# A six-stage Perceiver kernel: cross start, gqa's batch edge, a merged gated and relu stage, and gated attention's order

## The chip, the cores and the metric

The kernel runs on one core of a Trainium2 chip. The metric is the device time of one execution in microseconds; a kernel's time is the median of its runs.

## The reference, cut to what matters

x has 8 batches of 64 rows by 256. Six residual stages follow each other, each fed by a layer norm of x:

```python
x = x + xattn0(layernorm(x), ctx)   # 16 heads of 16, image and text keys (257 + 1344), softmax
x = x + attn0(layernorm(x))         # 16 heads of 128, 4 kv heads, per-head layernorm, rope, causal, gate
x = x + ffn0(layernorm(x))          # 8 experts, relu(x @ w[e] + b[e]), mean of the top 2 by gate logits
x = x + xattn1(layernorm(x), ctx)   # gqa: 16 heads of 128 over 4 kv heads, 1601 + 64 keys, rms norm, rope
x = x + attn1(layernorm(x))         # rotary attention of 16 heads of 16
x = x + ffn1(layernorm(x))          # 8 gelu experts and a shared one
```

attn0 is `out = softmax(q k^T / sqrt(128), causal) v * sigmoid(gate)`, then `out @ w_o.T`, where q and k are layer-normed by head with a weight and a bias and then rotated.

## The kernel before

Each engine has an instruction stream of its own, written out by hand. The streams wait for each other on semaphores wrapped in `Signal` (`at(t)` is the count after tile or batch t). Each stage is one `nc.Block()`. At its end its semaphores are cleared, and the next stage begins on all engines. No scheduler decides an order: an instruction stands where the code puts it.

**context_attention** (cross, 8 batches, 0 to about 594 us). SyncE issues all loads (L370 to L385): x, both key weights, ctxT of batch 0, then 11 small weights that share one semaphore `loaded`. VectorE fills the rows of `k_stack` that carry the peaks by four wide casts (L801, 16 partitions). Before its first matmul (L642) TensorE waits for all 15 loads, these casts and VectorE's small set-up (`ident_low`, L810). Keys come in chunks (`K.ident` turns; k_stack is filled through DRAM), and at chunk step j == 2 TensorE projects the queries, at j == 4 it turns them. ScalarE's first work is the norm's logarithm (L130), behind the wait for the same loads.

**gated_attention** (4 tiles of 128 rows, 600 to 804 us). For a tile TensorE turns the normed rows (L140), projects five units of q and k and one of v (L1829, ten and two chunk matmuls into two banks), the four gate groups (L1840), turns the 20 normed heads (L1852), multiplies scores (L1866), turns probabilities (L2133), weighs values (L1883) and projects out (L1897). ScalarE copies banks out (L1740, L1747), makes gates (L1762), scales turned heads (L1771). VectorE takes head statistics, normalises (L1956), multiplies by cosines and subtracts (L1965, L1971); GpSimd multiplies by sines and adds (L1723, L1726). `finish` (L1997) adds the residual, `copy_rows` copies the turned rows of the tile after next. `PairSoftmax` (L2092 to L2133) has VectorE, GpSimd and ScalarE between scores and turns.

**relu_experts** (4 tiles, 810 to 899 us). Its loads begin with the stage: TensorE turns x, multiplies gate logits (L2707, L2708), then four pairs of experts, each of two chunk matmuls in float32 (L2712) and a bias row against ones in float32 (L2714); ScalarE does relu with the weight of the expert (L2697), VectorE ranks the logits (L2600 to L2730), sums the experts (L2734) and adds the residual (L2739). The engines' loops are `Fori`. On ScalarE's queue the weights of the next stage (`GqaWeights.load`) are issued here.

**context_gqa** (8 batches, 903 to 2002 us). A batch has 2 query units and 16 key units, each a projection into one of three banks (L1349, L1359). ScalarE squares the bank (L1250), VectorE multiplies by cosine and sine (L1527, L1534), TensorE sums squares (L1375, L1378), GpSimd adds and multiplies (L1193, L1203). Between units the values are projected (L1387) by the table `VALUES_BY_UNIT` and copied by ScalarE (L1255). Then 32 trial steps in bf16 (L1409) find each query's peak; they begin after the last by_sin product (L1534). Scores (L1423), subtraction (L1557), exp (L1324) and weighing (L1436) follow in float32. At a batch's end TensorE already projects both query units of the next batch, turns the heads (L1466) and projects out (L1472); ScalarE copies the odd heads (L1334), VectorE adds the even heads and the residual (L1584, L1587).

The last stages (rotary and gelu, 2002 to 2170 us) are not changed.

The wait and the place of the values that the change touches in gqa:

```python
    VALUES_BY_UNIT = {1: 0, 5: 1, 9: 2, 13: 3}
...
                    pe.wait_ge(by_sin_done.sem, by_sin_done.at(b, UNITS))
                    pe.wait_ge(log_done.sem, log_done.at(b, GROUPS - 1))
                    for step in range(STEPS):
```

## Time and profile before

| what | us |
|---|---|
| runs | 2179.23, 2177.95, 2161.49 (median 2177.95) |
| profiled execution, its time | 2172.14 |
| span of that execution | 2170.4 |
| TensorE busy in it | 1825.8 (84%) |
| VectorE, ScalarE, GpSimd busy | 1277.3, 895.0, 562.2 |

The span runs from the first to the last instruction of the profiled execution, and its own time is 1.7 us longer. Busy shares are means over six stages that differ, so what a change is worth is read stage by stage. The granted clock is the share of TensorE's full clock: 1.00 is 2.4 GHz, 0.50 is 1.2 GHz. In a timeline row x counts the instructions merged into it.

### The profile page before, as it was taken

The numbers are of one execution on the slowest core, as the hardware profiler recorded it, in microseconds if no ns is written. First come the engines' busy times: TensorE is split into PE (matmuls) and PEld (weight loads), VectorE is DVE, ScalarE is ACT, GpSimd is POOL, SyncE is SP. The second block draws the span as 40 slices with busy tenths as digits, with TensorE's granted clock in tenths as the row PEclk, the third lists the DMA queues.
The fourth block names the chain that finished last, engine by engine and source line by source line (L and its number), as shares of the span: only waits on it lengthen the run. The fifth ranks groups of instructions, "written<-read, shape, count | busy, mean of one in ns | idle before, by whom it ended". The sixth has DMA issues, their size and how long they took to land. (4 is left out here: it accounts for less than half of the span.)

```text
span 2170.4 us, 38297 instructions
## 1 busy us (share of the span) xinstructions
PE 1825.8 (84%) x14008; PEld 1208.0 (56%) x14016; DVE 1277.3 (59%) x2463; ACT 895.0 (41%) x1488; POOL 562.2 (26%) x548
## 2 busy tenths in 40 slices
PE   4887897889548857689999999999999999998466
PEld 2454554555436642347749477493865848567244
DVE  7466554665146742486574764748657486662574
ACT  3444663556323422245252542525325263351123
POOL 6133321333023330051150602406024060420110
PEclk9999999999778986789999998999989999997578
DMA  3676366754520004121020200202012020100200
GB/s 124 160 187 150 111 138 163 177 139 115 128 90 9 6 16 172 50 64 47 20 67 27 83 30 29 71 13 83 30 35 78 5 78 30 53 29 3 63 16 25
DMA packets 92034, 158.00 MB, mean 73 GB/s; under 512 B 12167, under 2 KB 83221, under 8 KB 91157
## 3 DMA queue, kind: packets, MB, share of 16 engines
q1 hardware_dynamic: 58550, 103.66, 14.6%
q10 hardware_dynamic: 33376, 52.79, 11.1%
q8 instruction: 81, 1.33, 0.3%
q14 instruction: 27, 0.22, 0.0%
HBM read 133.39 MB, written 23.04 MB: 72 GB/s over the span
## 5 line engine op out<-in xcount | busy, mean ns | idle before, releaser
L1557 DVE TENSOR_TENSOR gqa_work<-gqa_big_ps,gqa_work 128x512 f32<-128x512 f32 x224 | 152.4, 689 | 135.0 <-PE gqa_big_ps L1423 118.8
L1436 PEld LDWEIGHTS gqa_pv_ps<-gqa_v,gqa_work 128*128 128x128 f32 (+1 forms) x1792 | 215.1, 191 | 9.0 <-issue 3.5
L1436 PE MATMUL gqa_pv_ps<-gqa_v,gqa_work 128*128 128x129 f32 (+1 forms) x1792 | 218.0, 275 | 0.0
L1423 PE MATMUL gqa_big_ps<-gqa_q,gqa_k 128*128 128x256 f32 (+1 forms) x896 | 213.0, 381 | 0.0
L1324 ACT ACTIVATE gqa_work<-gqa_work 128x1024 f32<-128x1024 f32 x112 | 118.4, 1057 | 227.3 <-DVE gqa_work L1557 227.3
L1387 PE MATMUL gqa_pv_ps<-gqa_weights_wv,gqa_weights_ctxT 128*128 128x512 f32 x416 | 207.7, 624 | 0.0
L1359 PE MATMUL gqa_big_ps<-gqa_weights_ctxT,gqa_weights_wk 128*128 128x416 f32 (+1 forms) x512 | 195.9, 525 | 7.6 <-DVE gqa_by_sin L1534 7.6
L1534 DVE SCALAR_TENSOR_TENSOR gqa_by_sin<-gqa_big_ps,gqa_norm_w,gqa_sin 64x416 f32<-64x416 f32 (+2 forms) x288 | 190.5, 662 | 6.7
L1193 POOL TENSOR_TENSOR gqa_q<-gqa_q,gqa_by_sin 128x512 f32<-128x512 f32 x16 | 20.3, 1272 | 622.1 <-DVE gqa_by_sin L1534 622.1
L1423 PEld LDWEIGHTS gqa_big_ps<-gqa_q,gqa_k 128*128 128x128 f32 (+1 forms) x896 | 155.2, 183 | 32.1 <-DVE gqa_work L1557 6.9
L1540 DVE TENSOR_REDUCE gqa_peaks<-gqa_big_ps 128x1 f32<-128x416 f32 (+1 forms) x256 | 134.1, 583 | 45.9 <-PE gqa_big_ps L1409 45.9
L1359 PEld LDWEIGHTS gqa_big_ps<-gqa_weights_ctxT,gqa_weights_wk 128*128 128x128 f32 x512 | 92.7, 190 | 111.2 <-issue 69.9
L1193 POOL TENSOR_TENSOR gqa_k<-gqa_k,gqa_by_sin 128x416 f32<-128x416 f32 (+1 forms) x128 | 127.3, 995 | 80.9 <-DVE gqa_by_sin L1534 77.4
L1203 POOL TENSOR_TENSOR gqa_k<-gqa_k,gqa_work 128x416 f32<-128x416 f32 (+1 forms) x128 | 134.4, 1070 | 8.2 <-DMA gqa_work<-gqa_rstd_rows 8.2
L1250 ACT ACTIVATE gqa_square<-gqa_big_ps 128x416 f32<-128x416 f32 (+2 forms) x144 | 75.1, 527 | 123.3 <-PE gqa_big_ps L1359 46.6
L1387 PEld LDWEIGHTS gqa_pv_ps<-gqa_weights_wv,gqa_weights_ctxT 128*128 128x128 f32 x416 | 82.1, 199 | 71.6 <-issue 65.7
L469 POOL TENSOR_TENSOR cross_k_square<-cross_k_square 128x448 f32<-128x448 f32 (+1 forms) x32 | 33.1, 1034 | 337.9 <-ACT cross_k_square L529 337.9
L592 ACT COPY cross_v<-cross_kv_ps 128x256 f32<-128x256 f32 (+1 forms) x112 | 40.1, 373 | 161.5 <-PE cross_kv_ps L686 117.2
L605 ACT ACTIVATE cross_prob<-cross_big_ps,cross_key_bias 128x1024 f32<-128x1024 f32 (+1 forms) x88 | 96.2, 1109 | 22.2 <-PE cross_big_ps L742 21.2
L742 PE MATMUL cross_big_ps<-cross_q_stack,cross_k_stack 128*128 128x64 bf16 (+2 forms) x1792 | 75.0, 198 | 31.8 <-issue 18.8
L1527 DVE SCALAR_TENSOR_TENSOR gqa_k<-gqa_big_ps,gqa_norm_w,gqa_cos 128x416 f32<-128x416 f32 (+1 forms) x128 | 83.3, 651 | 30.5 <-ACT gqa_square L1250 26.8
L1349 PE MATMUL gqa_big_ps<-gqa_xnT,gqa_weights_wq 128*128 128x64 f32 x576 | 97.2, 349 | 0.4 <-DVE gqa_xnT L126 0.4
(414 smaller groups left out, 3272.7 us busy)
## 6 DMA issues: line engine op xcount, KB each, us to landing
cross_k_stack<-cross_k_spread ACTq DMA_DIRECT2D x32, 672.0 KB, 14.1
gqa_work<-gqa_rstd_rows SPq DMA_DIRECT2D x24, 832.0 KB, 4.9
cross_k_stack<-cross_k_spread ACTq DMA_DIRECT2D x32, 528.8 KB, 9.8
gqa_weights_ctxT<-in_ctxT SPq DMA_DIRECT2D x7, 1601.0 KB, 6.7
cross_k_spread<-cross_k_parts SPq DMA_DIRECT2D x24, 448.0 KB, 6.5
cross_k_spread<-cross_k_parts SPq DMA_DIRECT2D x24, 352.5 KB, 2.9
gqa_pos<-in_pos SPq DMA_DIRECT2D x10, 800.5 KB, 4.1
gqa_work<-gqa_rstd_rows SPq DMA_DIRECT2D x8, 834.0 KB, 4.2
```

What stands on the lines that cost most here:

```text
L605: a.activation(prob[0:n, j % 2, :, :], big_ps[0:n, both:both + 2, :].rearrange("p c (g k) -> p (c g) k", g=4), ACT.Exp, bias=bias).then_in ...
L1193: g.tensor_tensor(exact, exact, view(by_sin[:, u % 2, :]), ALU.add).then_inc(summed.sem, 1)
L1203: g.tensor_tensor(exact, exact, view(reciprocal_root(u)), ALU.mult).then_inc(rope_done.sem, 1)
L1324: a.activation(now, now, ACT.Exp).then_inc(prob_done.sem, 1)
L1349: mm = pe.matmul(big_ps[:, u % 3, h * SEQ:(h + 1) * SEQ], wq[:, m, head * D:(head + 1) * D], N.xnT[:, m, :], start=(m == 0), stop=(m == CH ...
L1359: mm = pe.matmul(big_ps[:, u % 3, 0:hi - lo], wk[:, m, g * D:(g + 1) * D], ctxT[:, m, lo:hi], start=(m == 0), stop=(m == CH - 1))
L1387: mm = pe.matmul(value_bank(j)[0:n, :], ctxT[:, m, lo:lo + n], wv[:, m, :], start=(m == 0), stop=(m == CH - 1))
L1423: mm = pe.matmul(bank[:, g % 2 * 256:g % 2 * 256 + 256], k_sb[:, g, lo:lo + n], q_sb[:, 4 * g:4 * g + 4, :], start=(g % 2 == 0), stop=(g % ...
L1436: mm = pe.matmul(pv_ps[:, i // 3, i % 3 * 129:i % 3 * 129 + 129], prob[0:n, j % SLOTS, i, :], v_sb[0:n, j, i // 2, :], start=(j == 0 and i ...
L1534: last = v.scalar_tensor_tensor(view(by_sin[:, u % 2, :])[dst], raw[src], norm_w[src, which:which + 1], table(sin[src, :]), ALU.mult, ALU. ...
L1540: v.tensor_reduce(peaks[:, c, i:i + 1], big_ps[:, step % 4, 0:COLS[c][1] - COLS[c][0]], AX.X, ALU.max).then_inc(peak_done.sem, 1)
L1557: v.tensor_tensor(prob[0:n, j % SLOTS, 4 * half:4 * half + 4, :].rearrange("p i k -> p (i k)"), big_ps[0:n, 2 * (j % 2) + half, :], peak_r ...
```

## The change

1. **Cross start.** The loads are split over three semaphores and reordered: keys' weights first, then queries', then the rest, the residual last. TensorE waits for the keys' alone, for the others at j == 2 and j == 4. VectorE fills the even heads of the stack, ScalarE the odd ones.
2. **gqa.** The squares and rotations of the two query units of batch b + 1 stand at the end of batch b, ahead of the wait for the output projection. The fourth values projection moves from unit 13 to unit 17, the last, and its copy behind ScalarE's unit loop.
3. **One stage for gated attention and the relu experts.** The class `ReluExperts` runs in gated attention's Block. Its loads are issued there; tile 0's norm, turn, logits and choice happen during gated's tile 3. Its outputs use gated's banks, its loops are unrolled, x rows of all tiles stay in SBUF, y is double. The bias row is one bf16 matmul of its three split parts (`SplitRow`) per pair. gqa's weights share the memory of the gated weights, and are issued on ScalarE's queue behind the norm of expert tile 1. Both sets of semaphores are cleared after the Block.
4. **Gated order.** Tile 0's heads are turned ahead of its gates, ScalarE's scaling and VectorE's rotation likewise; units 0 and 1 of the next tile are projected ahead of scores; `finish(t - 1)` and `copy_rows(t + 1)` run inside the rotation of tile t.

```diff
-        LOADS = 15
-        loaded = S.dma("loaded", per=LOADS)
+        keys_loaded = S.dma("keys_loaded", per=6)
+        queries_loaded = S.dma("queries_loaded", per=3)
+        rest_loaded = S.dma("rest_loaded", per=6)
         pair_row_set = S.sig("pair_row_set", per=3)
-        stack_set = S.sig("stack_set", per=4)
+        stack_set_even = S.sig("stack_set_even", per=2)
+        stack_set_odd = S.sig("stack_set_odd", per=2)
...
+        def fill_stack(copy, eng, parity_of_head, done):
+
+            eng.wait_ge(pair_row_set.sem, pair_row_set.at(0, 3))
+            for kind, lo, n in ((IMG_VER, 0, IMG), (TXT_VER, IMG, TXT)):
+                copy(k_stack[PEAK_ROWS, parity_of_head:H:2, lo:lo + n],
+                     pair_row[:, kind, :].unsqueeze(2).broadcast_to([16, PAIRS, n])).then_inc(done.sem, 1)
...
-                pe.wait_ge(loaded.sem, loaded.at(0, LOADS))
-                pe.wait_ge(v_setup.sem, v_setup.at(0, 4))
-                pe.wait_ge(stack_set.sem, stack_set.at(0, 4))
-                pe.wait_ge(ones_set.sem, ones_set.at(0, 3))
+                pe.wait_ge(keys_loaded.sem, keys_loaded.at(0, 6))
...
                     if j == 4:
+                        if isinstance(b, int):
+                            pe.wait_ge(v_setup.sem, v_setup.at(0, 3))
+                            pe.wait_ge(ones_set.sem, ones_set.at(0, 3))
+                            pe.wait_ge(stack_set_even.sem, stack_set_even.at(0, 2))
+                            pe.wait_ge(stack_set_odd.sem, stack_set_odd.at(0, 2))
+                            pe.wait_ge(rest_loaded.sem, rest_loaded.at(0, 6))
...
+        flat = early.wqk[:, :, :].rearrange("p c n -> p (c n)")
+        self.wq = flat[:, 0:CH * H * D].rearrange("p (c n) -> p c n", c=CH)
+        self.wk = flat[:, CH * H * D:CH * (H + KV) * D].rearrange("p (c n) -> p c n", c=CH)
+        self.wv = early.wv
...
-    VALUES_BY_UNIT = {1: 0, 5: 1, 9: 2, 13: 3}
+    VALUES_BY_UNIT = {1: 0, 5: 1, 9: 2, 17: 3}
...
                             power(4)
-                            copy_values(3)
                         if u >= 16:
                             low_copy(Q_UNITS + KV + u - 16)
+                    copy_values(3)
...
+                    for u in range(Q_UNITS):
+                        squares(b + 1, u)
                     a.wait_ge(out_done.sem, out_done.at(b))
                     a.copy(odd_heads[:, :], misc_ps[SEQ:P, 256:512]).then_inc(odd_heads_done.sem, 1)
...
                     last.then_inc(attn_done.sem, 1)
+                    for u in range(Q_UNITS):
+                        rotate(b + 1, u)
                     v.wait_ge(out_done.sem, out_done.at(b))
...
+        experts = ReluExperts(nc, ctx, A, K, x_out, last_out,
+                              turn_ps=turn_ps[:, 0, 0:DIM].rearrange("p (c k) -> p c k", c=CH), logit_ps=turn_ps[:, 1, 0:8],
+                              out_ps=[score_ps[:, 0, :], score_ps[:, 1, :], probT_ps[:, 0, :], probT_ps[:, 1, :]],
+                              act_out=raw[:, 0:4, :].rearrange("p a (b d) -> p (a b) d", b=2))
...
                 copy_values(0)
                 head_power(0)
+                a.wait_ge(small_loaded.sem, small_loaded.at(0, 12))
+                scale_heads(0)
                 N.scalar(a, 1)
                 make_gates(0)
-                scale_heads(0)
                 for t in range(TILES):
                     if t + 1 < TILES:
                         for n in range(2):
...
                         copy_values(t + 1)
                         head_power(t + 1)
+                    else:
+                        experts.power(a, 0)
                     soft.copy_turned(a, t)
                     if t + 2 < TILES:
                         N.scalar(a, t + 2)
                     if t + 1 < TILES:
                         make_gates(t + 1)
                         scale_heads(t + 1)
+                experts.power(a, 1)
+                ahead.load(a)
+                a.wait_ge(out_done.sem, out_done.at(TILES - 1))
+                ahead.load_out(a)
+                for t in range(TILES):
+                    experts.scalar(a, t)
 
...
+                turn_heads(0)
                 project_gates(0)
                 turn_rows(1)
-                turn_heads(0)
+                project(1, range(2))
                 scores(0)
                 for t in range(TILES):
                     if t + 1 < TILES:
-                        project(t + 1)
+                        project(t + 1, range(2, UNITS + 1))
+                    else:
+                        experts.turn(pe, 0)
                     soft.tensor(pe, t, K.ident)
                     if t + 1 < TILES:
                         project_gates(t + 1)
+                    else:
+                        experts.weigh_experts(pe, 0)
                     weigh(t)
                     if t + 1 < TILES:
                         turn_heads(t + 1)
                     project_out(t)
                     if t + 2 < TILES:
                         turn_rows(t + 2)
+                        project(t + 2, range(2))
                     if t + 1 < TILES:
                         scores(t + 1)
+                for t in range(TILES):
+                    experts.tensor(pe, t)
 
...
+                        if n == UNITS - 2 and t > 0:
+                            finish(t - 1)
+                            if t + 1 < TILES:
+                                copy_rows(t + 1)
...
                 N.statistics(v, 1)
+                rotate(0)
                 N.normalise(v, 1)
                 copy_rows(1)
-                rotate(0)
                 for t in range(TILES):
                     soft.peaks(v, t)
...
                         normalise_heads(t + 1)
+                    else:
+                        experts.normalise(v, 0)
+                        experts.copy_turned(v, 0)
+                        experts.statistics(v, 1)
                     apply_gates(t)
                     if t + 2 < TILES:
                         N.normalise(v, t + 2)
                     if t + 1 < TILES:
                         rotate(t + 1)
-                    finish(t)
-                    if t + 2 < TILES:
-                        copy_rows(t + 2)
+                    else:
+                        experts.choose(v, 0)
+                        finish(t)
+                for t in range(TILES):
+                    experts.vector(v, t)
         S.clear()
...
+    def vector(self, v, t):
+        if t + 1 < TILES:
+            if t > 0:
+                self.statistics(v, t + 1)
+            self.normalise(v, t + 1)
+            self.copy_turned(v, t + 1)
+            self.choose(v, t + 1)
+        self.mix(v, t)
...
+    def run_pair(self, pe, t, pair):
+        if t > 0:
+            pe.wait_ge(self.relu_done.sem, self.relu_done.at(t - 1, 2 * pair + 2))
+        for c in range(CH):
+            pe.matmul(self.out_ps[pair], self.xnT[:, t % 2, c, :], self.expert_w[:, 2 * pair:2 * pair + 2, c, :],
+                      start=(c == 0), stop=False)
+        self.bias.add(pe, self.out_ps[pair], 2 * pair * DIM, (2 * pair + 2) * DIM).then_inc(self.expert_done.sem, 1)
...
+        def first_four(x, y):
+
+            with ExitStack() as stages:
+                early = GatedWeights(nc, stages, A)
+                context_attention(nc, K, x[0], x[1], A, early)
+                later = GqaWeights(nc, stages, A, early)
+                gated_and_relu(nc, K, by_tile(x[1]), by_tile(x[2]), by_tile(x[3]), A, early, later)
+                context_gqa(nc, K, x[3], y, A, later)
+                later.S.clear()
```

TensorE, from the first rows turned in gated attention on (`gated_xn` are normed rows, `gated_raw` heads, `gated_rope` rotated heads). Before:

```order
L140 MATMUL gated_proj_ps<-const_ident,gated_xn 128x128 x2
L1829 MATMUL gated_proj_ps<-gated_weights_wqk,gated_xnT 128x512 x10
L1829 MATMUL gated_proj_ps<-gated_weights_wv,gated_xnT 128x512 x2
L1840 MATMUL gated_proj_ps<-gated_xnT,gated_wg 128x128 x32
L140 MATMUL gated_proj_ps<-const_ident,gated_xn 128x128 x2
L1852 MATMUL gated_turn_ps<-const_ident,gated_raw 128x128 x20
L1866 MATMUL gated_score_ps<-gated_rope 64x64 x64
L1829 MATMUL gated_proj_ps<-gated_weights_wqk,gated_xnT 128x512 x10
L1829 MATMUL gated_proj_ps<-gated_weights_wv,gated_xnT 128x512 x2
L2133 MATMUL gated_probT_ps<-const_ident,gated_prob 128x128 x8
```

After:

```order
L140 MATMUL gated_proj_ps<-const_ident,gated_xn 128x128 x2
L1880 MATMUL gated_proj_ps<-gated_weights_wqk,gated_xnT 128x512 x10
L1880 MATMUL gated_proj_ps<-gated_weights_wv,gated_xnT 128x512 x2
L1903 MATMUL gated_turn_ps<-const_ident,gated_raw 128x128 x20
L1891 MATMUL gated_proj_ps<-gated_xnT,gated_wg 128x128 x32
L140 MATMUL gated_proj_ps<-const_ident,gated_xn 128x128 x2
L1880 MATMUL gated_proj_ps<-gated_weights_wqk,gated_xnT 128x512 x4
L1917 MATMUL gated_score_ps<-gated_rope 64x64 x64
L1880 MATMUL gated_proj_ps<-gated_weights_wqk,gated_xnT 128x512 x6
L1880 MATMUL gated_proj_ps<-gated_weights_wv,gated_xnT 128x512 x2
L2206 MATMUL gated_probT_ps<-const_ident,gated_prob 128x128 x8
```

The head turns moved ahead of the 32 gate matmuls, and of the ten q and k matmuls of the next tile four stand ahead of the 64 score matmuls of this row.

TensorE, from the last tile's values to the first expert pairs (`relu_ffn_xn` are the experts' normed rows). Before:

```order
L1883 MATMUL gated_score_ps<-gated_probT,gated_v 128x2x64 x8
L1883 MATMUL gated_probT_ps<-gated_probT,gated_v 128x2x64 x8
L1897 MATMUL gated_proj_ps<-gated_wo,gated_gated 128x256 x16
L1688 UNCONDITIONAL_BRANCH
L2700 UNCONDITIONAL_BRANCH
L140 MATMUL relu_ffn_turn_ps<-const_ident,relu_ffn_xn 128x128 x2
L2704 UNCONDITIONAL_BRANCH
L2704 ISA
L2707 MATMUL relu_ffn_logit_ps<-relu_ffn_gate_w,relu_ffn_xnT 128x8 x2
L2708 MATMUL relu_ffn_logit_ps<-relu_ffn_gate_b,const_ones 128x8
L2709 ISA
L2712 MATMUL relu_ffn_out_ps<-relu_ffn_expert_w,relu_ffn_xnT 128x512 x2
L2714 MATMUL relu_ffn_out_ps<-relu_ffn_expert_b,const_ones 128x512
```

After:

```order
L1917 MATMUL gated_score_ps<-gated_rope 64x64 x64
L2868 MATMUL gated_turn_ps<-const_ident,relu_ffn_xn 128x128 x2
L2206 MATMUL gated_probT_ps<-const_ident,gated_prob 128x128 x8
L2878 MATMUL gated_turn_ps<-relu_ffn_gate_w,relu_ffn_xnT 128x8 x2
L2879 MATMUL gated_turn_ps<-relu_ffn_gate_b,const_ones 128x8
L1934 MATMUL gated_score_ps<-gated_probT,gated_v 128x2x64 x8
L1934 MATMUL gated_probT_ps<-gated_probT,gated_v 128x2x64 x8
L1948 MATMUL gated_proj_ps<-gqa_weights_wo,gated_gated 128x256 x16
L2885 MATMUL gated_score_ps<-relu_ffn_expert_w,relu_ffn_xnT 128x512 x2
L2947 MATMUL gated_score_ps<-relu_ffn_bias_row,relu_ffn_bias_ones 128x512
L2885 MATMUL gated_score_ps<-relu_ffn_expert_w,relu_ffn_xnT 128x512 x2
L2947 MATMUL gated_score_ps<-relu_ffn_bias_row,relu_ffn_bias_ones 128x512
```

The turn and logits of expert tile 0 stand among gated's last tile, no branch of a new Block lies between, and the bias row is a bf16 `bias_row` matmul into gated's own banks.

VectorE, the end of a batch of gqa (`gqa_work` holds the attention here, `gqa_misc_ps` the output projection). Before:

```order
L1573 RECIPROCAL gqa_inv<-gqa_pv_ps 128x3 x2
L1573 RECIPROCAL gqa_inv<-gqa_pv_ps 128x2
L1578 TENSOR_SCALAR gqa_work<-gqa_pv_ps,gqa_inv 128x128 x8
L1582 ISA
L1583 REGISTER_ALU
L1584 TENSOR_TENSOR gqa_even_heads<-gqa_misc_ps,gqa_residual 64x256
L1587 TENSOR_TENSOR gqa_y<-gqa_even_heads,gqa_odd_heads 64x256
L1522 REGISTER_ALU
L1522 COMPARE_AND_BRANCH
```

After:

```order
L1598 RECIPROCAL gqa_inv<-gqa_pv_ps 128x2
L1603 TENSOR_SCALAR gqa_work<-gqa_pv_ps,gqa_inv 128x128 x8
L1545 ISA
L1547 SCALAR_TENSOR_TENSOR gqa_q<-gqa_big_ps,gqa_norm_w,gqa_cos 128x512
L1554 SCALAR_TENSOR_TENSOR gqa_by_sin<-gqa_big_ps,gqa_norm_w,gqa_sin 64x512 x2
L1545 REGISTER_ALU
L1547 SCALAR_TENSOR_TENSOR gqa_q<-gqa_big_ps,gqa_norm_w,gqa_cos 128x512
L1554 SCALAR_TENSOR_TENSOR gqa_by_sin<-gqa_big_ps,gqa_norm_w,gqa_sin 64x512 x2
L1609 ISA
L1610 REGISTER_ALU
L1611 TENSOR_TENSOR gqa_even_heads<-gqa_misc_ps,gqa_residual 64x256
L1614 TENSOR_TENSOR gqa_y<-gqa_even_heads,gqa_odd_heads 64x256
L1559 REGISTER_ALU
L1559 COMPARE_AND_BRANCH
```

The rotations of two query units came between the attention's scaling and the wait for the output projection.

## Rows read from the trace of the kernel before

**Rows 1.** Windows by stage: length, busy us, TensorE's granted clock, DMA share, GB/s.

```profile
600.00:804.00 204.00, 149.46 (x1240) 111.89 (x1240) 121.47 (x352) 72.72 (x133) 65.64 (x58) 0.87 0.09 29
...
900.00:2000.00 1100.00, 1042.20 (x5122) 707.66 (x5130) 698.04 (x1150) 457.29 (x703) 299.73 (x292) 0.94 0.14 45
```

**Rows 2.** Timeline of the first 45 us: start, us, engine, line, operation [idle before].

```profile
2.81 18.27 DVE L801 CAST cross_k_stack<-cross_pair_row 16x2056 bf16<-16x2056 f32 x4 [0.62 <-POOL cross_pair_row L450]
...
4.52 0.47 SPq L374 DMA_DIRECT2D gated_weights_wqk<-in_ctxT  x1
...
22.31 2.05 PE L642 MATMUL cross_kv_ps<-gated_weights_wqk,cross_wk 128*128 128x257 f32 x4 [22.31 <-DVE cross_ident_low L810]
...
23.29 0.29 ACT L130 ACTIVATE cross_ln_log_var<-cross_ln_mean_var,cross_ln_eps 64x1 f32<-64x1 f32 x1 [19.98 <-DVE cross_ln_mean_var L117]
...
44.29 0.93 ACT L551 CAST cross_k_parts<-cross_k 128x896 bf16<-128x896 f32 x1
```

**Rows 3.** DMA issues of the first 60 us, microseconds to landing last.

```profile
gated_weights_wqk<-in_ctxT SPq DMA_DIRECT2D x1, 1601.0 KB, 9.0
```

**Rows 4.** VectorE's timeline in gated attention's first tile.

```profile
622.17 5.21 DVE L1956 TENSOR_SCALAR gated_raw<-gated_raw,gated_head_mv,gated_head_rstd 128x128 f32<-128x128 f32 x20 [1.74 <-ACT gated_head_rstd L1755]
...
638.62 0.69 DVE L1965 TENSOR_TENSOR gated_by_cos<-gated_turned,gated_cos 128x512 f32<-128x512 f32 x1 [0.99 <-ACT gated_turned L1771]
```

**Rows 5.** TensorE's timeline in gated attention, first and last tile.

```profile
651.81 4.10 PE L1866 MATMUL gated_score_ps<-gated_rope 64*64 64x64 f32 x128 [10.63 <-POOL gated_rope L1726]
655.85 8.06 PE L1829 MATMUL gated_proj_ps<-gated_weights_wqk,gated_xnT 128*128 128x512 f32 x16
...
667.62 1.04 PE L2133 MATMUL gated_probT_ps<-const_ident,gated_prob 128*128 128x128 f32 x8
...
790.01 1.12 PE L2133 MATMUL gated_probT_ps<-const_ident,gated_prob 128*128 128x128 f32 x4 [5.39 <-POOL gated_prob L2114]
...
795.99 7.14 PE L1897 MATMUL gated_proj_ps<-gated_wo,gated_gated 128*128 128x256 f32 x32 [0.66 <-DVE gated_gated L1988]
```

**Rows 6.** TensorE's timeline in the relu experts, first and last tile.

```profile
824.18 0.66 PE L140 MATMUL relu_ffn_turn_ps<-const_ident,relu_ffn_xn 128*128 128x128 f32 x2 [21.05 <-DVE relu_ffn_xn L121]
...
890.67 1.98 PE L2712 MATMUL relu_ffn_out_ps<-relu_ffn_expert_w,relu_ffn_xnT 128*128 128x512 f32 x4
892.59 1.12 PE L2714 MATMUL relu_ffn_out_ps<-relu_ffn_expert_b,const_ones 1*128 1x512 f32 x2
```

**Rows 7.** VectorE's timeline from the end of gated attention into gqa.

```profile
810.03 0.06 DVE L105 MEMSET relu_ffn_ln_eps<- 128x1 f32 x1 [6.43 <-PEq L70]
...
894.62 3.59 DVE L2734 TENSOR_REDUCE relu_ffn_mixed<-relu_ffn_act_out 128x256 f32<-128x2048 f32 x1
898.43 0.43 DVE L2739 TENSOR_TENSOR relu_ffn_y<-relu_ffn_mixed,relu_ffn_residual 128x256 f32<-128x256 f32 x1 [0.22 <-DVE relu_ffn_mixed L2734]
903.17 0.06 DVE L105 MEMSET gqa_ln_eps<- 128x1 f32 x1 [4.32 <-PEq L70]
```

**Rows 8.** TensorE's bf16 bias rows in the last stage, ns min/median/max.

```profile
L2786 PE MATMUL rotary_pv_ps<-gelu_ffn_bias_row,gelu_ffn_bias_ones x2: 381/382/382, 2133.9 to 2151.9; 96*128 96x512 bf16 x2
```

**Rows 9.** DMA issues from 804 to 845 us, microseconds to landing last.

```profile
gqa_weights_wo<-in_L_xattn_Wo ACTq DMA_DIRECT2D x1, 2048.0 KB, 18.8
```

**Rows 10.** Waits of TensorE in gqa, eight batches: us, times, longest.

```profile
PE gqa_big_ps L1409 <- DVE gqa_by_sin L1534: 21.0, 8, 2.6
PE gqa_big_ps L1375 <- ACT gqa_square L1250: 7.8, 7, 1.1
```

**Rows 11.** Timeline of gqa's batch 1, last key units to first trials.

```profile
1099.95 0.65 DVE L1527 SCALAR_TENSOR_TENSOR gqa_k<-gqa_big_ps,gqa_norm_w,gqa_cos 128x416 f32<-128x416 f32 x1 [0.90 <-ACT gqa_square L1250]
...
1109.38 3.05 PE L1387 MATMUL gqa_pv_ps<-gqa_weights_wv,gqa_weights_ctxT 128*128 128x512 f32 x4
...
1112.97 1.88 PE L1387 MATMUL gqa_pv_ps<-gqa_weights_wv,gqa_weights_ctxT 128*128 128x512 f32 x4
```

**Rows 12.** One window of that stretch, columns as in rows 1.

```profile
1109.00:1110.00 1.00, 1.00 (x3) 0.68 (x2) 0.72 (x2) 0.12 (x1) 1.00 (x2) 0.50 0.02 7
```

397 lines of the change are left out of this document (230 added, 167 removed).

## Prediction

> **What bounds the kernel now.** I read the windows by stage first, then each edge that the change touches as a timeline, then the list of waits in gqa. In gqa, TensorE is busy 1042.2 of 1100 us at a granted clock of 0.94; in gated attention 149.5 of 204 us at 0.87 [rows 1]. So gqa has little idle time and gated attention much. The relu stage is the idlest: TensorE sits still until 824.18, though gated attention's output projection ended at 795.99 + 7.14 = 803.13 [rows 5, 6]. At the start TensorE's first matmul stands at 22.31 and waits for a copy of VectorE's queued behind 18.27 us of casts [rows 2]. The change works on idle time in all four places and leaves nearly all matmuls as they are. So each term is an edge moved earlier, checked against what is late next.
>
> **Cross start, -7.1 us.** VectorE casts for 18.27 us from 2.81 [rows 2]. That is 8 x (257 + 1344) elements a parity, 12,808, so 25,616 in all and 0.71 ns each. ScalarE gets half: its wide cast takes 0.93 us for 896 elements [rows 2], 1.04 ns each, so 13.3 us; begun about 2.9 it ends about 16.2. VectorE's half ends about 12. Next are the loads: ctxT is issued at 4.52 and takes 9.0 us [rows 2, 3], landing at 13.5, and one issue earlier after the change. So TensorE can begin at about 13 to 14, 8 to 9 us earlier. ScalarE's first own work, now at 23.29 [rows 2], goes only to 16.2, 7.1 earlier, and key chunks need ScalarE. I take the 7.1. If ScalarE catches up within the first batch it is 9; if its 16-partition cast is dearer than a 128-partition one by a third, 4.
>
> **Gated attention, -9.9 us.** In tile 0 VectorE normalises heads until 622.17 + 5.21 = 627.4, rotation begins only at 638.62, because the turns stand behind gates and the rows of tile 1 [rows 4], and scores start at 651.81 [rows 5], 13.2 after rotation begins. With heads turned first, rotation begins at about 628.0 (0.6 for statistics of tile 1 stand ahead) and ends about 640.5, 12.5 later. Then VectorE normalises and copies the rows of tile 1, 1.6; TensorE projects two units, a quarter of a 16-matmul row each, 8.06 / 2 = 4.0 [rows 5]. Scores start at 646.3: -5.5. The gates stand beside the rotation.
> In the later tiles four units instead of six follow scores: the probabilities' turns, now 667.62 - 655.9 = 11.7 after scores end [rows 5], come 2.4 earlier, no more, since ScalarE's copies pace them; gates then wait 0.4 less; but `finish` and `copy_rows` inside the rotation (two 0.42 operations and a queue step) and the two units make scores 0.95 later. Net -1.8 for two intervals. The last, with no new rows to turn, gives -2.8. Tile 3 gets the experts' turn and logits ahead of weighing, +2.0. Sum: -5.5 - 3.6 - 2.8 + 2.0 = -9.9. Bounds: the floor under the softmax is tile 3's, 790.01 after an idle of 5.39 [rows 5], so an interval can't gain more than 11.7 - 5.4 = 6.3, -18 in all with tile 0 and clock steps; if only tile 0 gains and the inner finish holds up GpSimd's sines, -3.
>
> **Merged relu stage, -43.0 us.** Now: from 803.13 to the last y at 898.43 + 0.43 = 898.86 [rows 5, 7], 95.7 us. After: the first pair may start when the output projection ends, since norm, turn and logits were done during tile 3. A pair is two chunks (1.92 from start to start) and a bias row. Now the row is 1.12 in float32 [rows 6]; in bf16 the same width took 0.38 in the last stage [rows 8]. A pair is 2.3, four are 9.2, the turn 0.66 at most [rows 6], with logits 1.1 in all: tile 0 is 10.3. In a middle tile VectorE must first sum the tile before, 3.59 [rows 7], plus y 0.43 and the norm 1.0, before TensorE can turn, though two pairs (4.6) cover part: about 2.1 of wait, 12.4 each. The last is 9.2 and the tail from last pair to y, 892.59 + 1.12 to 898.86, is 5.2 [rows 6, 7]. Sum: 10.3 + 12.4 + 12.4 + 9.2 + 5.2 = 49.5, so -46.2. The next stage started 903.17 - 898.86 = 4.3 later, relu's own start 6.43 after gated's last instruction [rows 7]; one Block edge is gone with the 46.2, but the edge left clears both sets, so I give it 7.5, +3.2. Weights of gqa are issued in this time; the last landed 18.8 us after its own issue [rows 9] and is issued when the output projection ends, inside 49.5 us. -43.0. Bounds: -50 if the middle tiles don't wait (-4.2) and the edge stays at 4.3; -30 if a middle and the first tile run at half clock and weights make gqa wait a few us.
>
> **gqa, -18.6 and -8.0 us.** At a batch's start TensorE waits for the query units' squares, 7.8 us in 7 times, 1.1 each; these are done a batch earlier: -1.1 x 7 = -7.7. Ahead of the trials it waits for VectorE's last by_sin, 21.0 in 8 times, 2.6 each [rows 10]. Values of 1.88 us [rows 11] move from unit 13 to behind the last unit, so the last four keys come earlier and the values fill the wait. VectorE idles 0.90 at such a unit [rows 11] for lack of squares, so it isn't the bound throughout. Of the 2.6 I take 1.35, midway between the least (0.75, if VectorE's chain stays where it is but for its idle time) and the 1.88: 8 x 1.35 = -10.9. Together -18.6. VectorE's rotations at the batch's end lie in idle time before the heads come, whose cover is TensorE's second query unit and output projection; uncovered they cost 4.5 a batch, in which case this term is nought.
> After that 2.6 us wait TensorE is at half clock for a moment: a window at 0.50 [rows 12], where four values matmuls take 3.05 instead of 1.88 [rows 11]. Some 1.0 us a batch goes with the wait: -8.0. Bounds -8 to -25 and 0 to -9.4 (8 x 1.17).
> The Trainium skill, "TensorE: Matmul & The Clock Gate", section "HAM oscillation — how this bites in real kernels", says that repeated waits make TensorE throttle again each time, so shortening waits should give back more than the wait. The trace agrees at this wait: 1.17 us on top of 2.6.
>
> **Sum.** -7.1 - 9.9 - 43.0 - 18.6 - 8.0 = -86.6. The profiled execution took 2172.1 us, so 2085.5; I say 2085. It lay 5.8 under the median of the runs, 2177.95, whose spread is 18; the same sum from the median gives 2091, inside the range.
>
> **The rivals.**
> *The gqa terms are missing* (chance 0.17). Trials also need GpSimd's products and `low` copies; if these, not VectorE, end last, the wait changes its name. For it: low_done is asked for at every second trial. Against: the list names VectorE all eight times [rows 10]. Then -60.0 - a little of the 7.7: about 2110.
> *The merged stage gives less* (0.12). TensorE at half clock in two expert tiles (3.05/1.88 of 9.2, +5.7 each), or gqa's weights late by a few us: 2100. For it: TensorE waited 21 us before the experts' first turn [rows 6] and is still busy in only part of gated's tail. Against: after the change it comes straight from 7 us of matmuls.
> *The clock stays full longer* (0.15). Gated attention is at 0.87 and has 149 us of TensorE work [rows 1]: full clock would give up to 0.13 x 149 = 19 us, half of it on the path; gqa 0.06 x 1042 = 62, of which I count 8. Of 9.5 and the 54 left, a third is 21: 2065. The same section of the Trainium skill's page "TensorE: Matmul & The Clock Gate" would lead here. For it: every part removes a wait. Against: most waits shrink and don't vanish, and gqa's other waits stay.
> *Slower* (0.03): the clock in gqa falls. With idle time gone, the granted clock over 1042 us of matmuls [rows 1] would have to fall from 0.94; the gain of 87 is used up at 1042 x (0.94/c - 1) = 87, c = 0.868; at 0.845 it is 117, so 2202. For it only that gated attention is at 0.87; against, gqa has its present clock with 95% busy already.
> Forecast case: 0.50. The remaining 0.03 is a mishap of several small terms that leaves the time within 1%.
>
> **How the numbers follow.** The likeliest case alone spans 2070 to 2100 (the terms' bounds rarely end on the same side). Rivals one and two reach 2110 and, with the runs' spread of some 8 us, 2118; rival three reaches 2065, and with the far ends of gated and relu 2054. Range 2054 to 2118. A measurement here tells about 1%, 22 us, from no change. Faster by over 1% needs under 2156: all cases but the last two, 0.94. Same 0.03, slower 0.03.
>
> **What would show it.** First matmul at 13 to 15 us, ScalarE's first logarithm near 16. Tile 0's scores of gated attention 5 to 6 us nearer to the stage's start, and a rotation that begins within a microsecond of the normed heads. From gated's last y to the experts' last, 49 us, in tiles of 10.3 and 12.4, bias rows of 0.38; one Block edge of about 7.5. In gqa the wait of TensorE before the first trials 1.3 instead of 2.6, the values behind it 1.88 instead of 3.05, a batch about 3.4 us shorter, and no wait for squares at its start. The prediction is wrong if the batches keep their length, if the experts' tiles take over 15, or if GpSimd or ScalarE becomes the name in front of the trials.

## The result and the profile after

The changed kernel takes 2111.68 us (median of 4 runs, 2101.59 to 2112.68) against 2173.52 before (4 runs of that chip): a ratio of 0.971, interval 0.966 to 0.977. Forecast were 2085 and a gain of 86.6; the profiled executions differ by 59.9 us of span (2170.4 and 2110.5).

Where the 59.9 come from, by the starts of VectorE's last y of each stage in both profiles (and of the first memset behind a stage's edge):

| stretch | before | after | difference | forecast |
|---|---|---|---|---|
| cross, to its last y | 592.9 | 595.1 | +2.2 | -7.1 |
| gated attention, to its last y | 210.3 | 197.2 | -13.1 | -9.9 |
| relu experts, to their last y | 95.3 | 46.6 | -48.7 | -46.2 |
| edge into gqa | 4.7 | 9.4 | +4.7 | +3.2 |
| gqa's first batch | 164.4 | 158.5 | -5.9 | gqa in all: -26.6 |
| gqa's other seven | 931.4 | 932.0 | +0.6 | |
| last stage | 171.5 | 171.7 | +0.2 | 0 |

The terms of the merged stage and of gated attention held; those of the cross start and of gqa brought almost nothing in this profile. First the windows of the changed kernel's stages, to be held against [rows 1]:

```profile
595.00:793.00 198.00, 149.75 (x1252) 110.80 (x1252) 126.14 (x368) 74.31 (x137) 68.72 (x67) 0.89 0.19 65
793.00:839.00 46.00, 35.48 (x103) 16.56 (x101) 23.18 (x39) 13.77 (x36) 0.00 (x0) 0.94 0.21 70
848.00:1939.00 1091.00, 1041.76 (x5122) 710.14 (x5130) 702.30 (x1156) 459.46 (x705) 299.44 (x292) 0.94 0.14 45
```

TensorE's busy time in gqa is what it was (1041.8 us now, 1042.2 before) and so is its clock, 0.94.

The start, against [rows 2]:

```profile
2.81 8.03 DVE L372 CAST cross_k_stack<-cross_pair_row 16x2056 bf16<-16x2056 f32 x2 [0.62 <-POOL cross_pair_row L459]
...
3.32 10.95 ACT L372 CAST cross_k_stack<-cross_pair_row 16x2056 bf16<-16x2056 f32 x2
...
11.17 3.10 DVE L816 CAST cross_ident_low<-const_ident 64x64 bf16<-64x64 f32 x1
...
14.54 2.08 PE L649 MATMUL cross_kv_ps<-gated_weights_wqk,cross_wk 128*128 128x257 f32 x4 [14.54 <-DMA cross_gk<-in_L_xattn_g_k]
...
16.32 0.28 DVE L819 TENSOR_SCALAR cross_gq<-cross_gq 64x256 f32<-64x256 f32 x1 [2.04 <-DMA cross_gq<-in_L_xattn_g_q]
...
17.68 0.29 ACT L130 ACTIVATE cross_ln_log_var<-cross_ln_mean_var,cross_ln_eps 64x1 f32<-64x1 f32 x1 [3.40 <-DVE cross_ln_mean_var L117]
...
24.07 5.10 PE L649 MATMUL cross_kv_ps<-gated_weights_wqk,cross_wk 128*128 128x448 f32 x8
```

The same eight matmuls in the kernel before:

```profile
28.12 3.27 PE L642 MATMUL cross_kv_ps<-gated_weights_wqk,cross_wk 128*128 128x448 f32 x8
```

TensorE starts 7.8 us earlier, ScalarE's logarithm 5.6. ScalarE was free at 14.3 and then waited 3.4 for VectorE, which waited for the queries' gain. Then eight matmuls take 5.10 us instead of 3.27. At 29.1 the lead is 2.2 us, at the first batch's y nothing. That these matmuls ran at half clock is a reading of their length: the profile's clock column shows 1.00 here.

TensorE in gated attention, against [rows 5]:

```profile
642.81 0.66 PE L140 MATMUL gated_proj_ps<-const_ident,gated_xn 128*128 128x128 f32 x2 [4.10 <-DVE gated_xn L121]
644.05 6.14 PE L1880 MATMUL gated_proj_ps<-gated_weights_wqk,gated_xnT 128*128 128x512 f32 x8 [0.59 <-DVE gated_xnT L126]
650.12 2.09 PE L1917 MATMUL gated_score_ps<-gated_rope 64*64 64x64 f32 x128
...
768.11 3.44 PE L1917 MATMUL gated_score_ps<-gated_rope 64*64 64x64 f32 x128 [3.71 <-DVE gated_rope L2030]
777.40 0.69 PE L2868 MATMUL gated_turn_ps<-const_ident,relu_ffn_xn 128*128 128x128 f32 x2 [5.85 <-DVE relu_ffn_xn L2804]
```

Tile 0's scores come 55.1 us after the cross stage's last y, 58.9 before: -3.9 where -5.5 was forecast. The two projections ahead of them took 6.14 instead of the 4.0 that I took, as they ran partly at half clock. From score to score the tiles now take 38.9, 40.5 and 38.6 us; before, 45.1, 44.5 and 39.8. From the last scores to y it is 2.3 longer.

TensorE in the experts, against [rows 6], and VectorE at the edge, against [rows 7]:

```profile
792.06 1.88 PE L2885 MATMUL gated_score_ps<-relu_ffn_expert_w,relu_ffn_xnT 128*128 128x512 f32 x4
793.78 0.38 PE L2947 MATMUL gated_score_ps<-relu_ffn_bias_row,relu_ffn_bias_ones 96*128 96x512 bf16 x1
794.00 1.88 PE L2885 MATMUL gated_score_ps<-relu_ffn_expert_w,relu_ffn_xnT 128*128 128x512 f32 x4
...
807.80 0.44 PE L2868 MATMUL gated_turn_ps<-const_ident,relu_ffn_xn 128*128 128x128 f32 x2 [2.88 <-DVE relu_ffn_xn L2804]
```

```profile
838.90 0.42 DVE L2831 TENSOR_TENSOR relu_ffn_y<-relu_ffn_mixed,relu_ffn_x 128x256 f32<-128x256 f32 x1
848.34 0.06 DVE L105 MEMSET gqa_ln_eps<- 128x1 f32 x1 [9.01 <-PEq L70]
```

A pair takes 1.94 us from start to start, of which the bias row is 0.22; the wait for the norm behind the sum of the experts is 2.9. The edge, which now clears two sets of semaphores, takes 9.0 against 4.32; no run shows how much of that is the second set.

TensorE's waits in gqa, from the stage's start to its end: the changed kernel, and two rows of the kernel before that [rows 10] left out.

```profile
PE gqa_big_ps L1430 <- DVE gqa_by_sin L1554: 17.9, 8, 2.2
PE gqa_big_ps L1380 <- DVE gqa_by_sin L1554: 11.6, 28, 1.5
PE gqa_pv_ps L1408 <- ACT gqa_v L1274: 7.0, 16, 0.7
PE gqa_big_ps L1396 <- ACT gqa_square L1262: 1.2, 1, 1.2
```

```profile
PE gqa_big_ps L1359 <- DVE gqa_by_sin L1534: 7.6, 20, 0.7
PE gqa_pv_ps L1378 <- ACT gqa_square L1250: 5.4, 8, 0.7
```

The waits for squares are gone but for one of 1.2 (7.8 before, and 5.4 in the key groups). But the one ahead of the trials went from 21.0 to 17.9 only, the one for VectorE's banks grew by 4.0, and 7.0 came at the values. VectorE's products in one batch's last seven key units follow each other with a single short gap:

```profile
1172.56 0.65 DVE L1547 SCALAR_TENSOR_TENSOR gqa_k<-gqa_big_ps,gqa_norm_w,gqa_cos 128x416 f32<-128x416 f32 x1 [0.22 <-ACT gqa_square L1262]
```

In sum TensorE's waits are about 0.7 us a batch shorter, and even this doesn't show: from the second batch on every batch takes 133.1 us. The end of one says why. The timeline of TensorE there, and a window of it (the second window is one batch's first trials):

```profile
1120.97 4.86 PE L1370 MATMUL gqa_big_ps<-gqa_xnT,gated_weights_wqk 128*128 128x64 f32 x32
...
1127.33 6.93 PE L1370 MATMUL gqa_big_ps<-gqa_xnT,gated_weights_wqk 128*128 128x64 f32 x32
...
1134.19 5.09 PE L1493 MATMUL gqa_misc_ps<-gqa_weights_wo,gqa_work 128*64 128x256 f32 x32
```

```profile
1124.00:1136.00 12.00, 12.00 (x59) 11.12 (x60) 3.29 (x5) 2.27 (x4) 1.27 (x1) 0.50 0.00 0
1047.00:1051.00 4.00, 4.00 (x15) 1.63 (x13) 2.69 (x6) 3.24 (x3) 4.00 (x5) 1.00 0.48 133
```

TensorE is busy for all of the 12.00 us and at half clock for all of them. The fall begins within a run of 32 matmuls of 64 columns; TensorE's waits all stand far ahead of it, before the first trials. The first trials (1047 to 1051), at half clock before, are at full clock now, as forecast. So the fall there went, and one came at the end of every batch. It isn't a new one: the kernel before has it, 17.1 us long, in three of its last seven batches, those of 137.4 and 138.4 us, and 3.4 us long in one. In the other three the same units run at full clock, in half the time:

```profile
1453.30 3.79 PE L1349 MATMUL gqa_big_ps<-gqa_xnT,gqa_weights_wq 128*128 128x64 f32 x32
...
1457.80 3.68 PE L1349 MATMUL gqa_big_ps<-gqa_xnT,gqa_weights_wq 128*128 128x64 f32 x32
1461.42 3.67 PE L1472 MATMUL gqa_misc_ps<-gqa_weights_wo,gqa_work 128*64 128x256 f32 x32
```

### The profile page after: what moved, and what is told of

Its sections match the earlier page's. It is cut to its first block and busy times, and to the rows that moved or that the text cites. A ratio compares the mean times of both kernels' runs of the same rounds, so it can differ in the third digit from the quotient of the medians.

```text
span 2110.5 us, 38208 instructions
## 1 busy us (share of the span) xinstructions
PE 1798.5 (85%) x13990; PEld 1204.6 (57%) x13998; DVE 1274.1 (60%) x2463; ACT 901.4 (43%) x1485; POOL 558.1 (26%) x555
## 5 line engine op out<-in xcount | busy, mean ns | idle before, releaser
L1380 PE MATMUL gqa_big_ps<-gqa_weights_ctxT,gated_weights_wqk 128*128 128x416 f32 (+1 forms) x512 | 198.9, 528 | 11.6 <-DVE gqa_by_sin L1554 11.6
L1408 PE MATMUL gqa_pv_ps<-gated_weights_wv,gqa_weights_ctxT 128*128 128x512 f32 x416 | 197.1, 596 | 7.0 <-ACT gqa_v L1274 7.0
L1380 PEld LDWEIGHTS gqa_big_ps<-gqa_weights_ctxT,gated_weights_wqk 128*128 128x128 f32 x512 | 91.6, 190 | 119.7 <-issue 67.3
L1262 ACT ACTIVATE gqa_square<-gqa_big_ps 128x416 f32<-128x416 f32 (+2 forms) x146 | 76.8, 527 | 150.7 <-PE gqa_big_ps L1380 46.2
L1408 PEld LDWEIGHTS gqa_pv_ps<-gated_weights_wv,gqa_weights_ctxT 128*128 128x128 f32 x416 | 76.5, 189 | 79.3 <-issue 60.2
L602 ACT COPY cross_v<-cross_kv_ps 128x256 f32<-128x256 f32 (+1 forms) x112 | 40.1, 373 | 161.8 <-PE cross_kv_ps L701 129.2
L1370 PE MATMUL gqa_big_ps<-gqa_xnT,gated_weights_wqk 128*128 128x64 f32 x576 | 104.4, 367 | 0.4 <-DVE gqa_xnT L126 0.4
L1370 PEld LDWEIGHTS gqa_big_ps<-gqa_xnT,gated_weights_wqk 128*128 128x128 f32 x576 | 102.9, 281 | 1.5 <-DVE gqa_xnT L126 0.6
```

Source lines behind the costliest of these rows:

```text
L1370: mm = pe.matmul(big_ps[:, u % 3, h * SEQ:(h + 1) * SEQ], wq[:, m, head * D:(head + 1) * D], N.xnT[:, m, :], start=(m == 0), stop=(m == CH ...
L1380: mm = pe.matmul(big_ps[:, u % 3, 0:hi - lo], wk[:, m, g * D:(g + 1) * D], ctxT[:, m, lo:hi], start=(m == 0), stop=(m == CH - 1))
L1408: mm = pe.matmul(value_bank(j)[0:n, :], ctxT[:, m, lo:lo + n], wv[:, m, :], start=(m == 0), stop=(m == CH - 1))
```

## The experiments

All are edits of the changed kernel, and the ratios are to the kernel before on the same chip. The runs come from three chips, where the kernel before has medians of 2157.0 (the base, gqa old, query units old, gated order old), 2158.1 (cross start old, units split, extra units) and 2164.2 us (the rest). So differences of a few us to the base can be told within the first group only. "Half clock" is the time at half clock between two y, by the granted clock. The batches are the differences of gqa's eight y starts.

**The changed kernel again.**

> The changed kernel once more, as the base for the others on the same chip. Theory P (the clock's pattern, not the waits, sets gqa's time): the eight batches of gqa take 133.1 us each again, because TensorE falls to half clock at the end of every one; in total about 2100 to 2113 us. Theory W (the waits I named are the whole story, and one profile was unlucky): a second profile shows batches of 129 us or less and a total near 2090.

2104.8 us (4 runs, 2103.3 to 2108.5), 0.976 of before (0.971 to 0.980). Batches: 128.3, 135.0, then five of 133.1. The total is the one of theory P, and so are five of seven batches; the length of 133.1 is not one profile's accident. This run is the base of the others.

**gqa as before.** The functions of the old stage, with `VALUES_BY_UNIT = {1: 0, 5: 1, 9: 2, 13: 3}`.

```diff
-                    for u in range(Q_UNITS, UNITS):
-                        rotate(b, u)
+                    for u in range(UNITS):
+                        rotate(b, u)
...
-                    for u in range(Q_UNITS):
-                        rotate(b + 1, u)
```

> The changed kernel with the whole gqa stage as before (squares and rotations of the query units at the batch's start, fourth values at unit 13). My forecast (W): the terms of -18.6 and -8.0 come back, +27 us against the changed kernel, 2138. Theory P: the waits come back (5 us a batch of idle), but batches of 129 and 137 us alternate again with a mean of about 133, so within 8 us of the changed kernel.

2109.8 us, 0.977 (0.972 to 0.982): 5.0 over the base by medians, inside both intervals, where the forecast's terms asked for 27. Batches 129.3, 137.4, 129.1, 129.3, 137.4, 129.2, 129.2. W fell.

**The two halves of it.** Query units old, then the values old:

```diff
-                    for u in range(Q_UNITS):
-                        squares(b + 1, u)
```

> Only the query units' squares and rotations back at the batch's start; the fourth values stay at unit 17. W: +7.7 us (eight waits for squares of 1.1). P: any sign, -15 to +15, set by where TensorE's half-clock stretches fall; the profile shows their places.

2096.8 us, 0.971 (0.966 to 0.977), 8 under the base by medians. The intervals of the ratios overlap, but on the one chip all four runs (2089.1 to 2102.3) lie below all four of the base (2103.3 to 2108.5). W asked for 7.7 more.

```diff
-    VALUES_BY_UNIT = {1: 0, 5: 1, 9: 2, 17: 3}
+    VALUES_BY_UNIT = {1: 0, 5: 1, 9: 2, 13: 3}
```

> Only the fourth values projection back at unit 13; the query units' squares and rotations stay at the batch's end. By my forecast +10.9 us of waiting and up to 8 of half clock in front of the trials. By theory P the sum is not what the waits say: batches of one repeated length or of two alternating ones, total within 8 us of the changed kernel.

2105.1 us, 0.973 (0.967 to 0.979); the forecast asked for 10.9 or more on top. So neither part of the change in gqa shows as a gain in the time, and the one with the query units looks like a small loss. The profiles say what each is worth once the clock is set aside. The last seven batches, with three further profiles whose gqa is that of the changed kernel, and with the experiments below:

| kernel | seven batches, us | half clock, us | less 0.484 of it |
|---|---|---|---|
| before | 931.4 | 81.9 | 891.7 |
| gqa old | 920.9 | 58.0 | 892.9 |
| query units old | 921.7 | 64.9 | 890.4 |
| values old | 922.6 | 71.7 | 887.9 |
| changed | 932.0 | 95.6 | 885.7 |
| changed again | 928.9 | 92.2 | 884.3 |
| gated order old | 932.0 | 95.6 | 885.7 |
| cross start old | 925.6 | 85.3 | 884.3 |
| wide units | 890.7 | 10.2 | 885.7 |
| extra units, two heads | 932.0 | 85.3 | 890.7 |
| extra units, eight heads | 979.7 | 143.4 | 910.3 |
| few units | 874.3 | 41.0 | 854.5 |
| units split | 918.6 | 71.7 | 883.9 |
| units split, query units old | 931.5 | 71.7 | 896.8 |

The 0.484 is fixed by two rows, changed and wide units: (932.0 - 890.7) / (95.6 - 10.2). The batches of the kernel before give the same by themselves: 137.4 with 20.5 us at half clock and 129.2 with 3.4, so 8.2 / 17.1 = 0.48. The rest of the last column is a result. The four profiles with one and the same gqa lie within 1.5 us, which is what the column can tell. Eight added heads are 32 matmuls, 3.68 us a batch by the row at full clock above, 25.8 in seven, and the column says 24.6; two heads are 6.4, and it says 5.0. Few units takes away seven eighths of two such runs, 45.1, and adds 2.0 of wait a batch, in sum -31, and it says -31.2. Only the last row is off: 4.7 for the query units and 3.2 for a wait for the heads make 893.6, not 896.8.

Old and new gqa differ by 6 to 7 us in seven batches, 4.7 of it the query units; the 2.2 of the values are hardly above the 1.5. By the waits it is (43.0 - 37.7) / 8 x 7 = 4.6, where the 43.0 has 9.0 for squares, all eight batches of them. The gqa terms of -26.6 were worth about -6, and 13.7 us more at half clock took those back in these batches.

**Few units.** Each query unit of the next batch with one head instead of eight; the queries of the other seven are left out:

```diff
-                        for h in range(QH):
+                        for h in (range(QH) if isinstance(b, int) else range(1)):
```

> In gqa each query unit of the next batch projects one head instead of eight; the other heads' queries are left out. About 8.6 us less of TensorE's full-clock work a batch (14 of every 16 head groups' matmuls). Theory P with the 64-column matmuls as the place where the clock falls: no half-clock time at the batch's end at all, batches of 133.1 - 6.8 - 8.6 less what then waits uncovered for the heads (up to 3 us), 118 to 121. Rival (the clock falls there by itself): half-clock time of 7 to 14 us stays in the turns and the output projection.

2047.9 us, 0.947 (0.942 to 0.953). Batches 124.2 to 125.7, where 118 to 121 was forecast, with 6.8 us at half clock still (3.4 in two of seven), at the batch's end and once ahead of the trials. The theory said none: so the full runs of 32 matmuls are not needed for a fall there. A second wait came too:

```profile
PE gqa_big_ps L1487 <- DVE gqa_work L1603: 16.0, 8, 2.0
```

TensorE now waits 2.0 us a batch for the heads that the first unit had covered, so this kernel can't tell a fall by the units' few columns from one by idle time.

**Wide units.** The same number of matmuls, the same weights loaded, twice the columns. They are columns of the value weights, so what comes out isn't the queries:

```diff
-                                mm = pe.matmul(big_ps[:, u % 3, h * SEQ:(h + 1) * SEQ],
-                                               wq[:, m, head * D:(head + 1) * D], N.xnT[:, m, :],
+                                mm = pe.matmul(big_ps[:, u % 3, wide[0]],
+                                               wq[:, m, head * D:(head + 1) * D], wide[1][:, m, 0:wide[0].stop - wide[0].start],
```

> In gqa the query units of batches 1 to 8 keep their number of matmuls and their weights, but each multiplies 128 columns (of the value weights) instead of the 64 of the normed rows, so what they compute is not the queries. If few columns a matmul are what lets the clock fall: no fall at the batch's end, batches of 127 to 129 us. If it is the stream of weight loads or the phase: 13.7 us at half clock and 133.1 again.

2067.5 us, 0.955 (0.950 to 0.961), 37 under the base's median. Five of seven batches take 126.7, with no half clock at all; the other two take 128.4 and 128.6, with 3.4 us of it at the end, and the second as much again ahead of the trials. TensorE's timeline and window at the end of one:

```profile
1245.25 3.84 PE L1371 MATMUL gqa_big_ps<-gated_weights_wv,gated_weights_wqk 128*128 128x128 f32 x32
...
1249.80 3.74 PE L1371 MATMUL gqa_big_ps<-gated_weights_wv,gated_weights_wqk 128*128 128x128 f32 x32
1253.46 3.67 PE L1494 MATMUL gqa_misc_ps<-gqa_weights_wo,gqa_work 128*64 128x256 f32 x32
```

```profile
1246.00:1257.80 11.80, 11.80 (x102) 10.04 (x101) 6.77 (x15) 2.54 (x5) 2.43 (x2) 1.00 0.00 0
```

More columns, less time: 32 matmuls of 128 columns take 3.74 us where 32 of 64 took 6.93, and the projection behind them 3.67 instead of 5.09. The double columns cost nothing by themselves, as 64 take 3.68 at full clock too. The waits are nearly the same (17.9, 11.5, 5.3 and 1.2 in the list). So the fall of 13.7 us at the end of each batch hangs on what the query units stream, and it costs 6.4 us a batch. It isn't all of the condition: with 64 columns three of seven batches of the kernel before had no fall there, and with the wide units two of seven have a short one. The edit changes the tensor that is streamed along with its columns; no run tells these two apart.

**Work added: extra units.** Two, then eight heads of the first query unit done twice:

```diff
+                    for h in range(2):
+                        for m in range(CH):
+                            pe.matmul(big_ps[:, 0, h * SEQ:(h + 1) * SEQ], wq[:, m, h * D:(h + 1) * D], N.xnT[:, m, :],
+                                      start=(m == 0), stop=(m == CH - 1))
                     unit(b + 1, 0)
```

> In gqa, four matmuls of the next batch's first query unit (two heads, 64 columns) are done twice, about 0.6 us more work a batch; the output is the same. W (time follows work): +5 us. P (the batch's length locks to the clock's pattern): either 133.1 again, +0, or the lock breaks and batches differ from each other by several us.

> The same with eight heads done twice, 32 of 64-column matmuls by the profile's count, 4.7 us more work a batch at full clock. W: +37 us. P: the half-clock stretch moves or its length changes, so that the batches are anything from 133 to 141, and not 137.8 throughout.

Two heads: 2110.9 us, 0.976 (0.970 to 0.981); batches alternate between 135.7 (17.1 us at half clock) and 130.8 (6.8), in sum 932.0, what it was. Eight heads: 2158.8 us, 0.999 (0.995 to 1.003), +54 by medians of two chips; every batch 140.0, 20.5 us at half clock. The 4.7 us a batch that I had expected for the work are at full clock 3.7, so work alone gives 29 in eight batches. In the time a small piece of work cost nothing and a large one nearly double; in the table's last column both cost what they are.

**Units split.** Half of each query unit goes ahead of the last weighing:

```diff
+                        if j == len(KEYS) - 1:
+                            pe.wait_ge(shifted.sem, shifted.at(b, 2 * len(KEYS) - 2))
+                            pe.wait_ge(N.xnT_done.sem, N.xnT_done.at(b + 1))
+                            for first in range(Q_UNITS):
+                                unit(b + 1, first, range(QH // 2))
                         weigh(j)
```

> In gqa, half of each of the next batch's two query units is projected ahead of the last weighing, so the 64-column matmuls no longer stand in two groups of 32 behind each other. Theory P with low activity as the trigger: the half-clock stretch at the batch's end shrinks from 13.7 us or goes, batches take 126 to 130 us instead of 133.1, 25 to 55 us less in all, about 2060 to 2085. Rival (the clock falls there for another reason, or the phase alone): 133 again or up to 4 us longer, since TensorE now waits up to 1 us for the heads.

2100.8 us, 0.971 (0.965 to 0.976), 4 under the base with overlapping intervals, where 25 to 55 were forecast. Four of seven batches take 129.9 or 130.0, and the stretch at their end is 6.8 us; three take 132.8 to 133.1, with 13.7. So the fall stays, half as long in four, though the units no longer stand in runs of 32.

> The two edits that came out fastest, together: half of the query units ahead of the last weighing, and the query units' squares and rotations at the next batch's start as in the kernel before. If the gains (8 and 4 us by medians) add: about 2093. Theory P: each only moved the phase, so together anything from 2090 to 2105, with half-clock stretches of 3.4 or 6.8 us a batch.

2113.6 us (6 runs), 0.979 (0.974 to 0.984), outside both forecasts. Two edits that came out faster than the base are slower than it together: 133.0 or 133.1 in every batch, 10.2 us at half clock. By the table's last column the query units' old place is no gain at all (890.4 against 885.7), and the split is none that can be told (883.9): their shorter times came with less half clock. No correct version here is shown to beat the changed kernel on all counts; the one with the query units old is the nearest.

**Gated order old.** The old sequence in TensorE's, ScalarE's and VectorE's streams, as in:

```diff
                 project(0, range(UNITS + 1))
-                turn_heads(0)
                 project_gates(0)
                 turn_rows(1)
-                project(1, range(2))
+                turn_heads(0)
                 scores(0)
```

> The changed kernel with gated attention's order as before (gates ahead of turned heads, a tile's projections all behind scores, finish behind the rotation), the rest of the merged stage kept. My forecast: the gated tiles get longer by about 10 to 12 us (the measured stage is 13.1 shorter with the change), about 2123. Rival: the measured 13.1 is mostly TensorE's clock (44 us at half clock instead of 61 in this stage), then the old order costs 5 or less.

2118.9 us, 0.982 (0.976 to 0.987), +14, near the 12 that I expected. The gated stretch takes 214.5 us against 197.2 to 198.3 in all kernels with the new order, 16.6 more than in the base. From score to score it takes 45.1, 44.6, 42.1: the first two are those of the kernel before, the third is 2.3 longer. The rival's 5 or less falls, but not its reason: the old order brings the half clock back with it. The stage has 68.3 us of it against 51.5 in the base, the first interval 11.0 against none, and the third 5.1 against 0.7 in the kernel before. So the 16.6 are what the order is worth with the clock that comes with it, and how they divide stays open. The experts among tile 3 cost 2.3: from the last scores to y it is 24.2 here and in the base, 21.9 in the kernel before.

**Cross start old.**

```diff
-                pe.wait_ge(keys_loaded.sem, keys_loaded.at(0, 6))
+                pe.wait_ge(loaded.sem, loaded.at(0, LOADS))
```

> The changed kernel with the start of cross attention as before (one load semaphore, all casts on VectorE). My forecast: +7.1 us, 2118. Theory C (the 7.8 us by which TensorE's first matmul moved were given back, 3.4 of them as half clock right behind it and the rest in half-clock stretches within the first batches): the end of the cross stage stands within 2.5 us of the changed kernel's, the total within 3.

2110.2 us, 0.977 (0.972 to 0.982), +5.4 by medians of two chips, with overlapping intervals. The cross stage's last y stands at 598.0 here and at 592.9 in the kernel before; in the twelve profiles with the new start it lies between 585.1 and 595.1 (mean 590.4). The profile that the table above uses is the latest of the twelve. The theory's 2.5 us is missed, if narrowly (2.9 to that profile), and neither does anything here show my 7.1: a gain of about 5 on the means is likely, but two profiles with the old start are few, and kernels with the same start differ by 10 us here.

## Why the prediction came out as it did

The direction and range held; the size was off by some 27 us, and it is known where. That the time still fell inside the range is in part luck: the likeliest case ended at 2100, and what stretched the range to 2118 were rivals whose mechanisms didn't come. The prediction had also named a sign of being wrong, batches that keep their length, and in gqa that is what they did.

- **Cross, -7.1.** The step by which ScalarE's first own work "goes only to 16.2" failed: ScalarE's cast was even quicker (10.95, not 13.3), but its first work hangs on VectorE's norm, which stood behind `gq` and a 3.10 us copy, and came at 17.68. And TensorE, started earlier, took 5.10 us instead of 3.27 for eight matmuls, as at half clock. In the profile compared that left 2.2 us at 29 and nothing at the end; over all profiles about 5 are likely.
- **Gated, -9.9.** Measured -13.1, from -3.9 in tile 0 (forecast -5.5), -6.3, -4.0 and -1.2 between scores (forecast -1.8, -1.8, -2.8), and +2.3 behind the last (forecast +2.0). The term of the middle intervals was undersized, and that two misses of other signs stand beside it makes the sum look better than it was. The first interval had, before, 11.0 us at half clock and has none now (its scores alone took 4.10 us and take 2.09); the stage's half-clock time went from 61.4 to 44.4 us. I hadn't priced that.
- **Relu, -46.2.** Measured -48.7. Tile 0 takes 8.8 instead of 10.3: the bias row costs 0.22 from start to start, not 0.38. The wait in the middle tiles was 2.9, not 2.1; the last tile's four pairs took 7.7, not 9.2. The tail (5.0 for 5.2) and the hidden weight loads held.
- **Edge, +3.2.** It was +4.7: the edge with both sets was sized at 7.5 and took 9.0.
- **gqa, -18.6.** The squares' wait went, as said. "Of the 2.6 I take 1.35" failed: the wait shrank by 0.4, and the waits at the banks and values took 11.0 back. VectorE's chain of products sets the trials' start: over one batch's last seven units it idles 0.22 us in sum, where before it idled up to 0.90 at one. So values moved under it fill little. Both terms together were worth about 6 in seven batches.
- **gqa's clock, -8.0.** The fall ahead of the trials did go, though the wait ahead of it hardly shrank. "Goes with the wait" left out that the clock has another place to fall. In seven batches half-clock time rose from 81.9 to 95.6 us, while in the first it went from 44.7 to 29.3, which goes with the 5.9 us that this batch lost. Over the stage it is 126.6 and 124.9: the term was worth nothing.

The rival "gqa terms are missing" named 2110, and that number came, by luck. Its mechanism didn't: VectorE, not GpSimd or ScalarE, still ends the wait. The rival "the clock stays full longer" had the right quantity and the wrong sign in gqa, and wide units show its size: 37 us. The page that it leaned on, "TensorE: Matmul & The Clock Gate" of the Trainium skill, tells in "HAM oscillation — how this bites in real kernels" of falls by waits for DMA, longer ones than the 2.6 us here; here the dearest fall came with TensorE busy for 12.00 of 12.00 us.

What stays open: why the fall lasts 3.4, 6.8, 13.7, 17.1 or 20.5 us, or doesn't come, with nearly the same work ahead, and why most edited kernels repeat one length or two. Edits of a fraction of a microsecond choose among these lengths, and no run here says how.

## What to carry to other kernels

Look at the granted clock of every stretch before a wait is priced: where TensorE is busy and at half clock, a change's own gain can vanish into it. Here a run of matmuls of 64 columns, each with weights of its own, was such a place. To judge a small edit, compare half-clock time along with time, over all repetitions of a loop, and see first how far equal kernels differ; here the parts added up only that way, but for one of fourteen rows.

## What the hardware showed that I had not expected

- The clock fell to 0.50 with TensorE busy 12.00 of 12.00 us, behind matmuls of 64 columns, and with 128 columns it stayed full in five of seven batches, which made the double work faster (3.74 against 6.93 us). At full clock 64 columns take 3.68: as long as 128.
- The kernel before has batches of 129.2 and 137.4 us in one execution. One such difference, 8.2 us, is as much as most single edits here moved the whole kernel.
- In gqa 1 us at half clock cost 0.48 us of time, in kernels from 10.2 to 143.4 us of it in seven batches.
- The same cast of 16 partitions took ScalarE 10.95 us and VectorE 8.03 for the other half, side by side; before, VectorE took 18.27 for both.
